# One more scan block with half of its updates on TensorE, and the last batch's coefficients at earlier slots

### What is the reference?

```python
Bm, Cm, dt = jnp.split(xn @ W_xproj.T, 3, axis=-1)
dt = jnp.tanh(dt @ W_dt.T + b_dt) * 0.01
Ad = 1.0 + dt * (-jnp.tanh(A_log))
Bd = Bm * jnp.minimum(jnp.linalg.norm(xn, axis=-1, keepdims=True), 1.0)
def step(h, inputs):
    ad, bd, xt, ct = inputs
    h = jnp.clip(h * ad[:, :, None] + bd[:, :, None] * xt[:, None, :], -10.0, 10.0)
    return h, jnp.einsum('bd,bdh->bh', ct, h)
_, ys = jax.lax.scan(step, h0, (Ad, Bd, xn, Cm))       # over 128 tokens
y = ys.transpose(1, 0, 2) + D * xn
return y * jax.nn.silu(gate) @ W_out.T
```

### What does the change do?

`LAST` becomes 23 and with it `TAIL` 34. Block 23 takes two of every four updates from TensorE and eight of its sixteen broadcast loads fall away; TensorE runs iteration 34 in the order of `tail`. In that iteration, where only the coefficients of batch 31 are left to make, the scaling of B moves from slot 3 to 2, the transposes `coefT` from 6 to 3 and from bank ps2 to pa, the copies from 7 to 4, the decay from 8 to 5 and the store from 9 to 6. The load `cf` of block 24 moves from slot 11 to 8, its derived coefficients from slots 13 and 14 to 12 and 13.

```diff
-LAST = NJ - GB
+LAST = NJ - GB - 1
 TAIL = LAST + L_SCAN
 BANKS_TAIL = {
-    "pa": [("z0", L_OUT), ("z1", L_OUT), ("out", L_OUT)],
+    "pa": [("coefT", L_COEF), ("z0", L_OUT), ("z1", L_OUT), ("out", L_OUT)],
...
-                if t == 0 or load == BT * LAST:
+                if t == 0 or t == 2 and step > BT * LAST:
                     sp.wait_ge(s_xst, 64 * GB * (g + 1))
...
-                        if load + 2 < BT * LAST + 8 * GB:
+                        if load + 2 < BT * LAST + 8 * (NJ - LAST):
                             x_rows(load + 2)
...
-                    if e == LAST:
-                        sp.wait_ge(s_xst, 64 * NB)
+                    if e <= LAST + 1:
+                        sp.wait_ge(s_xst, 64 * GB * (e // GB + 1))
                         sp.wait_ge(*filled("pv", NB - 1))
-                    elif e >= LAST + 2:
+                    else:
                         sp.wait_ge(s_up, BT * (e - LAST - 1))
...
-                    if s == 9:
+                    if s == (6 if c + L_COEF >= TAIL else 9):
                         sp.wait_ge(s_a, c + 1)
                         sp.wait_ge(*emptied("coefT", c))
                         sp.dma_start(raw_d[g, :, b], raw[:]).then_inc(s_rst, 16)
...
-                    if s == (6 if e > LAST else 11):
+                    if s == (6 if e > LAST + 1 else 8 if e == LAST + 1 else 11):
                         if k == 0:
                             sp.wait_ge(s_rst, 16 * GB * (g + 1))
...
             def derived(s, e):
-                if s == (11 if e > LAST else 14):
+                if s == (11 if e > LAST + 1 else 13 if e == LAST + 1 else 14):
...
             def coefficients(s, c):
-                if s == 7:
+                if s == (4 if c + L_COEF >= TAIL else 7):
...
             def derived(s, e):
-                if s == (10 if e > LAST else 13):
+                if s == (10 if e > LAST + 1 else 12 if e == LAST + 1 else 13):
...
             def coefficients(s, c):
-                if s == 3:
+                if s == (2 if c + L_COEF >= TAIL else 3):
...
-                if s == 8:
+                if s == (5 if c + L_COEF >= TAIL else 8):
...
             def coefficients(s, c):
-                if s == 6:
+                if s == (3 if c + L_COEF >= TAIL else 6):
                     pe.wait_ge(s_b, c + 1)
                     begin("coefT", c)
                     for part in range(3):
-                        last = nc.tensor.transpose(bank["ps2"][0:DS, T * part:T * part + T], proj[:, DS * part:DS * part + DS], ident[:])
+                        last = nc.tensor.transpose(bank[home("coefT", c)][0:DS, T * part:T * part + T], proj[:, DS * part:DS * part + DS], ident[:])
...
             def two_updates(j, q):
                     if j == LAST:
-                        for name, n in (("proj", NB - 1), ("p1", NB - 1), ("z0", LAST - 2), ("z1", LAST - 2)):
+                        for name, n in (("proj", NB - 1), ("p1", NB - 1), ("pp", NB - 1), ("c1", NB - 1)):
                             pe.wait_ge(*emptied(name, n))
...
             def tail(s, i):
+                if active(i, L_COEF):
+                    coefficients(s, i - L_COEF)
```

More of the change, by code:

```diff
@@ L598, in coefficients @@
                     nc.scalar.activation(flat(xc[:]), xn_tok[:], ACT.Square, accum_out=norm[:, 0:1]).then_inc(s_ss, 1)
-                if s == 7:
+                if s == (4 if c + L_COEF >= TAIL else 7):
                     act.wait_ge(*filled("coefT", c))
                     act.wait_ge(s_rst, 16 * c)
-                    nc.scalar.activation(raw[:, 0:2, :], chunks(bank["ps2"][0:DS, 0:2 * T], 2), ACT.Copy)
-                    nc.scalar.activation(dt_t[:], bank["ps2"][0:DS, 2 * T:3 * T], ACT.Tanh, bias=small[:, 0:1]).then_inc(free["ps2"], 1)
+                    src = bank[home("coefT", c)]
+                    nc.scalar.activation(raw[:, 0:2, :], chunks(src[0:DS, 0:2 * T], 2), ACT.Copy)
+                    nc.scalar.activation(dt_t[:], src[0:DS, 2 * T:3 * T], ACT.Tanh, bias=small[:, 0:1]).then_inc(free[home("coefT", c)], 1)
             def gates(s, j):
@@ L1024, in coefficients @@
                     for part in range(3):
-                        last = nc.tensor.transpose(bank["ps2"][0:DS, T * part:T * part + T], proj[:, DS * part:DS * part + DS], ident[:])
-                    last.then_inc(full["ps2"], 1)
+                        last = nc.tensor.transpose(bank[home("coefT", c)][0:DS, T * part:T * part + T], proj[:, DS * part:DS * part + DS], ident[:])
+                    last.then_inc(full[home("coefT", c)], 1)
             def quad(j, q):
```

### Where does the old version spend its time?

One profiled execution on the slowest core, in us unless ns is written; L12 is line 12 of the kernel. 1 busy time (PEld: TensorE's weight loads), 2 busy tenths in 40 slices (PEclk: granted clock), 3 DMA queues, 4 the chain that ended last, 5 costly groups with the idle time before them and its releaser, 6 DMA issues.

```text
span 2057.8 us, 38343 instructions
## 1 busy us (share of the span) xinstructions
PE 1912.0 (93%) x14628; PEld 1294.9 (63%) x14628; DVE 1684.0 (82%) x2787; ACT 1102.0 (54%) x2392; POOL 587.1 (29%) x502
## 2 busy tenths in 40 slices
PE   6888888889999999999999999999999996799997
PEld 5777867776666667677666666776677663233332
DVE  3465556679999999999999999999999998688885
ACT  3333443346666666656566666666556665434332
POOL 0222121223322233333332232333333322233322
PEclk9999999999999999999999999999999998899999
DMA  7011111147677767677776777777777667776672
GB/s 292 22 42 48 38 32 32 43 124 206 189 199 200 199 196 199 190 204 206 195 189 191 198 204 193 197 198 190 204 206 195 190 179 211 191 185 173 174 179 77
DMA packets 120006, 338.64 MB, mean 165 GB/s; under 512 B 26368, under 2 KB 27392, under 8 KB 118928
## 3 DMA queue, kind: packets, MB, share of 16 engines
q1 hardware_dynamic: 119824, 336.19, 59.4%
HBM read 301.80 MB, written 34.34 MB: 163 GB/s over the span
## 4 chain that ended last, share of the span: by engine, by line
PE 63%; DVE 13%; ACT 9%; issue 8%; DMA 4%; POOL 1%; SPq 0%; DVEq 0%; ACTq 0%; POOLq 0%
PE pi L932 19%; PE pa L932 10%; PE pa L1104 8%; PE py L1036 7%; DVE ring L722 5%; PE pa L939 5%; DVE xc L803 4%; PE ps L925 3%; ACT prob L556 3%; PE pi L1092 3%; ACT xc L575 2%; DMA xb<-xn_d 2%; PE ps L957 2%; DMA x_o<-x_d 2%; PE ps L980 2%
## 5 line engine op out<-in xcount | busy, mean ns | idle before, releaser
L722 DVE CUSTOM_DVE_ANT_0 ring<-ring,xb,top 128x1024 f32<-128x1024 f32 x448 | 624.0, 1393 | 24.2 <-ACT xb L524 12.4
L524 ACT ACTIVATE xb<-xb,bq 128x1024 f32<-128x1024 f32 x448 | 512.1, 1145 | 138.1 <-DMA xb<-xn_d 136.6
L427 POOL TENSOR_TENSOR prob<-prob,rinv 128x512 f32<-128x512 f32 x128 | 134.1, 1051 | 583.6 <-DVE rinv L765 583.6
L1036 PE MATMUL py<-ring,c_bd 128*32 128x512 f32 x2048 | 252.5, 611 | 32.2 <-DVE ring L722 32.2
L932 PE MATMUL pi<-xn_t,w 128*128 128x128 f32 x2048 | 255.5, 286 | 27.5 <-DVE xn_t L750 24.3
L932 PEld LDWEIGHTS pi<-xn_t,w 128*128 128x128 f32 x2048 | 249.9, 202 | 42.8 <-DVE xn_t L750 28.0
L803 DVE SCALAR_TENSOR_TENSOR xc<-xr,cvec,xc 128x128 f32<-128x128 f32 x768 | 257.9, 403 | 0.5 <-ACT xc L575 0.4
L1104 PE MATMUL pa<-w_out,z_t 128*128 128x512 f32 x512 | 245.1, 613 | 0.7 <-ACT z_t L528 0.7
L556 ACT ACTIVATE prob<-ps,nmax 128x128 f32<-128x128 f32 x512 | 177.8, 357 | 2.6 <-DVE nmax L759 2.6
L1104 PEld LDWEIGHTS pa<-w_out,z_t 128*128 128x128 f32 x512 | 90.5, 191 | 123.4 <-issue 122.3
L1036 PEld LDWEIGHTS py<-ring,c_bd 128*32 128x32 f32 x2048 | 54.3, 110 | 166.8 <-issue 127.0
(11 more groups left out here) (146 smaller groups left out, 2988.4 us busy)
## 6 DMA issues: line engine op xcount, KB each, us to landing
xb<-xn_d SPq DMA_DIRECT2D x448, 512.0 KB, 4.9
xn_d<-xn_tok SPq DMA_DIRECT2D x128, 128.0 KB
zb<-xn_d SPq DMA_DIRECT2D x32, 512.0 KB, 5.1
x_tok<-in_x SPq DMA_DIRECT2D x32, 256.0 KB, 3.9
s_res<-in_cond SPq DMA_DIRECT2D x32, 256.0 KB, 4.4
s_res<-in_x_t SPq DMA_DIRECT2D x32, 256.0 KB, 7.0
x_d<-thg SPq DMA_DIRECT2D x128, 64.0 KB
x_o<-x_d SPq DMA_DIRECT2D x32, 256.0 KB, 4.5
```

Source lines behind the costliest of these rows:

```text
L427: nc.gpsimd.tensor_tensor(prob[:, j], prob[:, j], rinv[:, 4 * j:4 * j + 4, None].to_broadcast([P, 4, T]), ALU.mult).then_inc(s_pr, 1)
L524: nc.scalar.activation(xb[buf][:], xb[buf][:], ACT.Copy, scale=bq[e % 2][:, s:s + 1]).then_inc(s_u, 1)
L722: nc.vector._custom_dve(bass.dve_ops.TENSOR_ADD_SAT, out=ring[:, entry(j, s), :], in0=ring[:, entry(j, s - 1), :], in1=u, s0=top[par][:, s ...
L1036: last = nc.tensor.matmul(py[32 * col:32 * col + 32, H * half:H * half + H], c_bd[j % 2][:, s, :], ring[:, entry(j, s), H * half:H * half ...
```

### How fast was the old version?

| what | value |
|---|---|
| time, median of 3 runs (lowest to highest) | 2066.46 us (2054.15 to 2069.01) |
| the profiled execution's own time | 2059.59 us |
| its span | 2057.8 us |
| TensorE busy with matmuls (PE) | 1912.0 us, 93% |
| VectorE busy (DVE) | 1684.0 us, 82% |
| ScalarE busy (ACT) | 1102.0 us, 54% |
| GpSimd busy (POOL) | 587.1 us, 29% |
| scan steps on VectorE (L722) | 624.0 us, 448 of them shown, 1393 ns each |
| updates on ScalarE (L524) | 512.1 us, 448, 1145 ns each |

### Did it help?

The kernel needs nearly the same time, 0.27% less.

The changed kernel takes 2055.93 us (median of 20 runs, 2048.1 to 2067.93), the kernel before 2060.99 us (20 runs beside it, 2054.15 to 2069.01). The ratio is 0.9973, 95% interval 0.9961 to 0.9986: 5.6 us faster by the ratio, 3 to 8 us by its interval. The profiled execution took 2055.25 us, its span is 2053.5 us.

What follows compares the result with a forecast made beforehand. Block 23 was taken as bound by its waits, its followers by TensorE. Saving 14.1 - 2 - 3, about 9 us, with the rest of the span unchanged, gave 2057 us, range 2046 to 2067 us.

Steps and rivals of the forecast that it cites:

- the 9 us of forecast saving: Block 23, on the path that sets the end: 14.1 us at most, less about 2 and some 3, about 9 us, 0.45%.
- What bounds block 23: Block 23, 46.3 us, is bound by its waits; the blocks behind it, 31.7 and 32.7 us, by TensorE.
- Behind broadcast loads on a busy queue ... I expect that both waits shrink: Block 23: 13.1 us from store to dependent load and VectorE's 7.44 us idle shrink with halved broadcast loads and earlier store.
- Both halves are needed: Block 23: halving broadcast loads and drawing the store forward three slots were together expected to shrink both waits; no separate sizes.
- 14.1 us at most: Upper bound on the gain: block 23 at the pace of its followers, 46.3 - 32.2 us.
- 2 us for the late first step: Deduction, by estimate: block 23's first step waits about 2 us for its TensorE updates behind the last projection.
- 3 us for the clock: Deduction of some 3 us: block 23's granted clock was 0.76 against 0.95 to 0.97 behind it; TensorE's earlier idle time remains.
- The way to the other side: TensorE, in order behind the coefficients' chain, delays quads and gates; block 23 unchanged or 5 us longer, near 2072 us.

### Why the time fell by a quarter of a per cent only

The forecast was 2057 us, in a range of 2046 to 2067, within 1% the likeliest case. The measured 2055.93 us lies in it. That the two agree to 1 us is luck: the 9 us of forecast saving were taken off 2066.46 us, the median of 3 runs of the kernel before, and 20 runs give 2060.99 us. From there the same sum gives 2052 us. It is the saving that should be compared, 9 us forecast against 5.6 measured, and of its steps the one on the cause of the waits failed.

The main cause of the small gain: the two loads of x rows for block 24's TensorE updates (its pair loads) run on about 2 of 16 DMA engines, and the change puts the 24 KB load of coefficients for which block 23 waits right behind them. That load landed 12.8 us after its issue. With only the order of the pair loads and the coefficient load exchanged it landed in 5.3 us and block 23 took 33.3 us in place of 42.6; the whole kernel then took 0.9956 of the kernel before's time, about 9 us less, though this ratio isn't apart from the changed kernel's 0.9973 beyond their intervals. With the pair loads of blocks 23 and 24 cut into loads of 32 rows the kernel took 2043.84 us in place of 2055.93, which is clear of noise (0.9919 against 0.9973).

- **What bounds block 23: right in part.** It was said to be bound by waits, the blocks behind it by TensorE. With all pair loads cut into loads of 32 rows, the blocks behind take 30.4 us each with TensorE busy 29.0, in the changed kernel and, to 0.1 us, in the kernel before. But the 31.7 and 32.7 us taken as their pace were 1.3 and 2.3 us above that because of the same loads. In block 25 of the changed kernel TensorE waits 2.25 us for the load of `x_o`, which took 11.8 us to land, the clock is 0.90, and the block takes 34.6 us.
- **"Behind broadcast loads on a busy queue ... I expect that both waits shrink" (the store's 13.1 us and VectorE's 7.44 us): the step that failed.** The prediction took the volume of the broadcast loads for the cause of both waits, and had VectorE's row come late because SyncE issued it late. The change removed half of them in block 23, the DMA share fell to 0.53, and a 24 KB load still took 12.8 us. In the kernel before, the broadcast row for which VectorE sat idle 7.44 us had been issued over 9 us before it was scaled; with only the pair loads of that kernel cut into loads of 32 rows, VectorE's longest wait for an update made from such a row fell from 7.4 to 1.7 us. The store's wait shrank, from 13.1 to 1.5 us, because the store now goes ahead of the pair loads; the load's grew from 4.5 to 12.8 us, because it is issued right behind them. Both could have been read beforehand: in the trace of the kernel before the pair loads are issued 2 us ahead of the store, at 1757.17 us, and their source pattern in the code has 2 as its outermost dimension.
- **Both halves are needed: implied, and right for block 23.** Earlier coefficients alone gave 0.9984 (0.9965 to 1.0002) with block 23 at 46.9 us; TensorE's updates alone gave 1.0008 (0.9991 to 1.0025) with 46.6 us; together they gave 0.9973 (0.9961 to 0.9986) with 42.6. By the whole time, the first of the two isn't told apart from the change.
- **14.1 us at most, the distance of block 23 to its followers: right as a bound on the block in these runs.** Free of the wait, block 23 took 33.3 and 34.3 us, 12 to 13 us below 46.3.
- **2 us for the late first step: measured at 2.7, in the main for another reason.** Block 22 grew from 49.6 to 52.3 us; the first step of block 23 came after 4.13 us of idle VectorE, at the end of the chain of B's block diagonal on GpSimd, its transposes and the first updates. With all pair loads cut into loads of 32 rows block 22 took 49.6 us and the idle time was 1.55 us, with those of blocks 23 and 24 alone cut 50.0 us and 1.47 us. So most of the 2.7 us came with the pair loads of block 23, which the change adds to block 22: in the changed kernel the coefficient store and load of that stretch landed in 12.1 and 9.3 us, before in 3.9 and 4.2 us.
- **3 us for the clock: the size fits, the reason is not shown.** Without the wait for the coefficients block 23 exceeds the 30.4 us by 2.9 and 3.9 us, at a granted clock of 0.98 and 0.96; how much of that is the clock is not shown. In the changed kernel the wait made the clock worse, 0.86 over the block: TensorE stood still from 1767.4 to 1772.8 us, then was granted 0.50, that is 1.2 of 2.4 GHz, to 1776 and a mean of 0.67 to 1779.7, and eight matmuls of the output took 5.96 us where the kernel with the exchanged issues needed 3.60 at a clock of 1.00. "TensorE: Matmul & The Clock Gate" of the Trainium skill, "Part 1: The HAM clock gate", says that the throttled clock is the default state and activity releases it; the trace agrees. So the wait cost its 5.56 us and, by an estimate from these two executions, over 2 us (5.96 - 3.60) behind it.
- **The way to the other side, TensorE held up behind the coefficients, didn't occur.** Their transposes ran at 1748.96 us between other work with no idle ahead of them.

One thing stays open: the sum over blocks in single profiled executions. Blocks 22 and 23 together went from 95.8 to 94.9 us only, while the medians of 20 runs differ by 5.1 us. The profiled executions differ by 4.3 us in their spans: 1.7 of it had been reached at the start of block 19, long ahead of the change, and 1.9 fall behind the start of block 31. That start of block 19 varies between 1517.7 and 1524.4 us from kernel to kernel, and the blocks of the tail vary between 30.4 and 34.7 us from one to the next as long as the pair loads are narrow (on about 2 engines each). So the 5.6 us are measured as a whole, and where most of them come from is not shown.

### What carries over to other kernels?

When a small transfer lands late, read which transfers stand ahead of it and on how many engines they run, not only how many bytes are in flight: the sign in this case was a DMA share of 0.14 while landings took over 10 us. Moving an issue forward helps only if it doesn't end up behind such a transfer; here exchanging the two was worth 9.3 us in the block of a profiled execution, and putting the 32 rows in place of the 2 halves outermost, as two DMAs, 17 us in all. A critical store and the load that reads it back are a pair: forecast both landings, each by what is issued ahead of it in the new order.

### What did the runs show of the hardware?

- Two DMAs of 128 KB with 2 as their source's slowest dimension held back what was issued behind them on the same queue: a 24 KB load landed after 12.8 us, a 512 KB load after 13.1 us. As loads of 32 rows, in the same order, these landed after 4.8 and 5.3 us.
- That also made blocks of equal work uneven: with the narrow loads they took 30.4 to 34.7 us, without them 30.4 us seven times in a row.
- In block 25 of the changed kernel TensorE stood still for 2.25 us, for an input that landed late, and was then granted a mean clock of 0.52 for 5.5 us and 0.57 for 1.8 us more, most of it at 1.2 GHz. Beside the block of the same number with all pair loads cut, TensorE was busy 2.6 us longer in it (31.57 against 28.96); this and the wait stand against the 4.2 us by which it is longer (34.6 against 30.4).
